# Normalising stages of a two-layer decoder: second norm's factor taken from the first variance, both roots together, scale and weight in one instruction

## The chip, the core and the metric

One core of a Trainium2 chip runs the whole program in a single launch. The metric is device time in microseconds. The profiled execution's span is from the first to the last instruction on that core.

## The reference, cut to what matters

The program is a decoder of two layers over 2 x 1024 tokens of width 256, in f32. Each layer is self-attention, cross-attention to a short context and a mixture of eight experts; each sublayer works on a layer norm of the residual stream. Three places matter here, where a second norm follows the first directly, or a weighted rms norm stands before the experts:

```python
def _layernorm(x, axis=-1, eps=1e-05):
    m = jnp.mean(x, axis=axis, keepdims=True)
    v = jnp.var(x, axis=axis, keepdims=True)
    return (x - m) / jnp.sqrt(v + eps)
...
x = x + _L0_ffn_ref(_layernorm(x, axis=-1), ...)     # inside: mu, var, (x - mu) * rsqrt(var + LN_EPS) once more
...
def _rmsnorm(x, w):
    rms = jax.lax.rsqrt(jnp.mean(xf * xf, axis=-1, keepdims=True) + EPS)
    return (xf * rms).astype(x.dtype) * w
...
h = x + _attention(_rmsnorm(x, ln1_w), wq, wk, wv, wo)   # x is a layer norm's result
h = h + _moe(_rmsnorm(h, ln2_w), gate_w, w1, w2, w3)
```

The result of a layer norm has mean 0 and variance v / (v + eps). A second norm of it, layer or rms, therefore has the factor sqrt(v + eps) / sqrt((1 + eps) v + eps^2), which needs only the first variance v.

## The kernel before

The program alternates attention stages (a0, a1, a3, a4, a5), expert stages (e2, e6) and token stages (t0 to t6); between two stages all engines meet at a barrier. All token stages are built by one function, `token_stage`. It walks over eight chunks of 256 tokens (CT = 2 tiles of 128). Its work is a pipeline of three steps, written out per engine by `in_stages`: in step c an engine's `front` is chunk c, its `middle` chunk c-1 and its `back` chunk c-2. Every engine runs its own list in order, and semaphores join them.

For one chunk the work is, in order:

- SP loads the attention's rows into one of two buffers (L532), from chunk 2 on.
- TensorE multiplies them by the output weights into psY (L642; this product is called y here, 8 instructions for a chunk, 32 in t4).
- VectorE adds psY to the residual rows (L836, `y_free`), takes `bn_stats` and `bn_aggr` of them (`moments`, L810, L813), and ScalarE takes the root (`root`, L696); VectorE inverts it (L824) and writes the normalised rows xn (L853 or L855, `normalise`).
- TensorE transposes xn into psX (L684), ScalarE copies that to xT (`turned_rows`, L758 or L761), and TensorE multiplies xT by the stage's projection weights (L665, L670) or by the router's weights (L674). In its own list TensorE does y of chunk c, then the projections of chunk c-2, then the transposes of chunk c-1.
- The projections of attention stages are emptied by ScalarE into an f32 and a bf16 part (L733, L735); VectorE makes the rest (L905), ScalarE casts it (L749), GpSimd subtracts for the third part (L484) and issues the stores (L488, L502). The router's logits are copied by VectorE (L944, `values`).

The stages differ by `norm`:

- "ln" (t0, t1, t3, t4): the above. The change leaves their instructions as they are.
- "ln_ln" (t2, before experts e2): xn is kept as Y (L702, ScalarE) and transposed for the router; VectorE takes the moments of xn, ScalarE a second root, VectorE a second pass to z (L874), which GpSimd stores to memory (L583) for the experts' gather. SP stores the new X (L558) after the addition; the next load stands behind that store in SP's list.
- "ln_rms" (t5, before self-attention a5): xn is kept as Y; VectorE takes the moments of xn, and two small products give the mean square (L816, L818); after the second root xn is scaled in place (L880), and only then transposed. In ScalarE's list the second root comes after the evictions of the chunk before.
- "rms" (t6, before experts e6): mean square by L816 and L818, then xn = row / rms (L853), a drain, and xn times the weight row (L861) over the whole chunk. GpSimd stores xn; the chain of SP's store and load is as in t2.

In t2 and t6 `values` copies the logits of chunk c-1 at the end of VectorE's step c, which waits for TensorE's router products of that chunk; these come after y of chunk c+1 in TensorE's list.

Of the kernel before, what the change touches and what calls it, by code (L numbers as in the profile page):

```python
# [88 lines left out]
def wait(eng, sem, value):  # L89

    if not isinstance(value, int) or value > 0:
        eng.wait_ge(sem, value)
# [220 lines left out]
def setup_stage(nc, G, x, context):  # L313
    with Stage(nc, "init") as st:
# [9 lines left out]
        with st.block() as block:  # L324
# [7 lines left out]
            def _(pool):  # L332
                for t in (G["ident"], mS, mT, G["sel16"]):
                    pool.memset(t[:], 0.0).then_inc(filled, 1)
                pool.memset(G["eps"][:], EPS)
                pool.memset(G["lower"][:], 1.0).then_inc(filled, 1)
                pool.memset(G["ones"][:], 1.0)
# [42 lines left out]
def token_stage(nc, G, tag, weights, *, norm, attn=None, resid=None, units=(), wide=None, heads_group=4, hd=16, outs=None,  # L380
# [13 lines left out]
    assert 2 * NU % RP == 0 and (NS <= 1 or NS % 2 == 0)  # L394
    passes = 1 if norm in ("ln", "rms") else 2
    dve_frees = [u >= n_units + n_rot for u in range(NU)]

    with Stage(nc, tag) as st:
# [14 lines left out]
        ms = st.sb("ms", [P, CT, 2])  # L413
        sd = st.sb("sd", [P, CT, 1])
        rs = st.sb("rs", [P, CT, 1])
        if NS:
# [25 lines left out]
        pu_ready, act_free, dve_free = st.sem("proj_ready"), st.sem("proj_free_act"), st.sem("proj_free_dve")  # L442
        keep_y = norm in ("ln_ln", "ln_rms")
        if keep_y:
            y_kept, kept_ready = st.sem("y_kept"), st.sem("kept_ready")
        parts_ready, rotated = st.sem("parts_ready"), st.sem("rotated")
# [74 lines left out]
        with st.block() as block:  # L521
# [98 lines left out]
            def _(pe):  # L620
# [9 lines left out]
                def step(first, front, back):  # L630
# [46 lines left out]
                    if front:  # L677
                        c, p, r = front
                        pe.wait_ge(xn_ready, c + 1)

                        wait(pe, xT_ready, c - 1)
                        for t in range(CT):
                            for k in range(KD):
                                mm = pe.transpose(psX[p][:, t, k, :], xn[p][:, t, k * P:(k + 1) * P], G["ident"][:])  # L684
                        mm.then_inc(turned, 1)
# [4 lines left out]
            def _(act):  # L690
                def root(front, q):

                    c, p, r = front
                    act.wait_ge(var_ready, c * passes + q + 1)
                    src = mv[:, :, 1:2] if not (norm == "rms" or (norm == "ln_rms" and q)) else ms[:, :, 1:2]
                    act.activation(sd[:], src, ACT.Sqrt, bias=G["eps"][:]).then_inc(sd_ready, 1)  # L696

                def keep(front):

                    c, p, r = front  # L700
                    act.wait_ge(xn_ready if norm == "ln_ln" else kept_ready, c + 1)
                    act.activation(G["Y"][:, bass.ds(c * CT, CT), :], xn[p][:], ACT.Copy).then_inc(y_kept, 1)  # L702

# [62 lines left out]
                def step(front, middle, back):  # L766
                    in_parts = NS and wide is None
                    if front:
                        root(front, 0)
                    if back and in_parts and not rope:  # L770
                        second_part(back)
                    if front and keep_y:
                        keep(front)
                    if middle:
                        projections(middle)
                    if front and passes == 2:
                        root(front, 1)
                    if back and rope:
# [18 lines left out]
            def _(dve):  # L797
# [22 lines left out]

                def inverse_root(c, q):

                    dve.wait_ge(sd_ready, c * passes + q + 1)
                    dve.reciprocal(rs[:], sd[:])  # L824
                    dve.drain()

                def row_of(c, t):
                    return resid[:, bass.ds(c * CT + t, 1), :].rearrange("p t d -> p (t d)")
# [13 lines left out]
                def normalise(front):  # L842

                    c, p, r = front
                    inverse_root(c, 0)
                    wait(dve, turned, c - 1)
                    if norm == "rms":
                        wait(dve, z_out[p], r * 16)
                    if norm == "ln_ln":
                        wait(dve, y_kept, c - 1)  # L850
                    for t in range(CT):
                        if norm == "rms":
                            ins = dve.tensor_scalar(xn[p][:, t, :], row_of(c, t), rs[:, t, :], None, ALU.mult)  # L853
                        else:
                            ins = dve.tensor_scalar(xn[p][:, t, :], row_of(c, t), mv[:, t, 0:1], rs[:, t, :],  # L855
                                                    ALU.subtract, ALU.mult)
                    if norm == "ln":
                        ins.then_inc(xn_ready, 1)
                    elif norm == "rms":
                        dve.drain()  # L860
                        dve.tensor_tensor(xn[p][:], xn[p][:], ln2s[:].unsqueeze(1).broadcast_to([P, CT, D]), ALU.mult).then_inc(xn_ready, 1)  # L861
                    else:
                        ins.then_inc(kept_ready if norm == "ln_rms" else xn_ready, 1)
                        dve.drain()
                        moments(lambda t: xn[p][:, t, :], norm == "ln_rms")

                def normalise_again(front):

                    c, p, r = front
                    inverse_root(c, 1)  # L870
                    if norm == "ln_ln":
                        wait(dve, z_out[p], r * 16)
                        for t in range(CT):
                            ins = dve.tensor_scalar(z[p][:, t, :], xn[p][:, t, :],  # L874
                                                    mv[:, t, 0:1], rs[:, t, :], ALU.subtract, ALU.mult)
                        ins.then_inc(z_ready, 1)
                    else:
                        dve.wait_ge(y_kept, c + 1)
                        for t in range(CT):
                            ins = dve.tensor_scalar(xn[p][:, t, :], xn[p][:, t, :], rs[:, t, :], None, ALU.mult)  # L880
                        ins.then_inc(xn_ready, 1)
# [66 lines left out]
                def step(front, middle, back):  # L948
# [1742 lines left out]
def decoder(nc, A, out):  # L2691
# [23 lines left out]
    with Stage(nc, "g") as g:  # L2715
# [11 lines left out]
        G["zerosb"] = g.sb("zerosb", [P, 512], BF16)  # L2727
        G["eps"], G["tick"] = g.sb("eps", [P, 1]), g.sb("tick", [1, 1])
        G["ctx_keys"] = [g.sb(f"ctx_keys{l}", [P, 2, HEADS // 4, 2, B, SC], BF16) for l in range(2)]
# [137 lines left out]
```

## Time and profile before

| | us |
|---|---|
| median of 3 runs | 2716.7 |
| lowest and highest | 2716.07, 2718.21 |
| profiled execution, span | 2717.2 |
| mean granted TensorE clock over the span | 0.900 |
| busy: PE, DVE, ACT, POOL | 2370.1, 1606.5, 1134.0, 1024.0 |

PE is TensorE's matmuls, PEld its weight loads, DVE VectorE, ACT ScalarE, POOL GpSimd, SP the queue of transfers; an engine's name with a q is its sequencer. A timeline row has start, duration, engine, line, operation, output and inputs, shape, the number of like instructions merged in the row, and in brackets the idle time of the engine ahead of it with what ended it. Granted clock 1.00 is 2.4 GHz, 0.50 is 1.2 GHz. Stages t2, t5 and t6 lie at about 581 to 636, 1896 to 1983 and 2383 to 2432 us.

### The profile page before, as it was taken

To read this page: it belongs to the slowest core of one execution; us is meant where nothing else is said; L and a number is where in the kernel's file an instruction comes from. 1 tells how busy PE (TensorE), PEld (TensorE's weight loads), DVE (VectorE), ACT (ScalarE), POOL (GpSimd) and SP (SyncE) were. 2 spreads that over 40 slices of the span, in tenths; PEclk is the share of its full clock that TensorE was granted. 3 is DMA by queue.
4 is the path that set the end of the run, shared out by engine and by line. 5 is a ranking of instruction groups with operands and counts; after the bars stand their busy time and mean duration, and the time that the engine had idled before them with its cause. 6 is when DMAs were issued, how large, how long until landed. Compare 5 with 4: busy or idle time off the path is not lost. (4 is left out here: it accounts for less than half of the span.)

```text
span 2717.2 us, 44857 instructions
## 1 busy us (share of the span) xinstructions
PE 2370.1 (87%) x16084; PEld 1261.6 (46%) x16088; DVE 1606.5 (59%) x2652; ACT 1134.0 (42%) x2058; POOL 1024.0 (38%) x799
## 2 busy tenths in 40 slices
PE   6688998776997996999999999967869999959998
PEld 5533335235986772333333333732612222247887
DVE  5778874665433335666666663355769999563222
ACT  3435665331102332444444444233537777812221
POOL 3621003312442114777777777121530000015665
PEclk8879999567998998999999999965969999969999
DMA  4422212437995563222222221433431211046665
GB/s 146 134 77 57 70 32 86 99 89 212 348 338 168 194 222 104 85 71 86 83 67 90 82 70 52 156 101 76 136 97 34 64 33 37 13 121 186 186 199 144
DMA packets 233133, 315.50 MB, mean 116 GB/s; under 512 B 56837, under 2 KB 173855, under 8 KB 232446
## 3 DMA queue, kind: packets, MB, share of 16 engines
q1 hardware_dynamic: 191692, 240.91, 27.9%
q0 software_dynamic: 35232, 66.39, 10.2%
q10 hardware_dynamic: 6034, 5.89, 0.8%
q8 instruction: 107, 1.75, 0.3%
q14 instruction: 68, 0.56, 0.1%
HBM read 215.59 MB, written 96.83 MB: 115 GB/s over the span
## 5 line engine op out<-in xcount | busy, mean ns | idle before, releaser
L1731 ACT ACTIVATE a_probs<-a_cols 128x512 f32<-128x512 f32 (+3 forms) x896 | 445.3, 549 | 245.9 <-PE a_cols L1669 165.3
L1745 DVE TENSOR_REDUCE a_mxw<-a_rows 128x2 f32<-128x1024 f32 (+1 forms) x448 | 475.4, 1099 | 66.8 <-PE a_rows L1627 39.2
L2197 DVE TENSOR_REDUCE a_mxw<-a_rows 128x2 f32<-128x1024 f32 x248 | 303.5, 1224 | 198.7 <-PE a_rows L2008 196.1
L2176 ACT ACTIVATE a_probs<-a_cols 128x1024 f32<-128x1024 f32 x256 | 262.0, 1025 | 257.7 <-PE a_cols L2053 239.9
L1989 POOL TENSOR_TENSOR a_sums<-a_sums,a_probs 128x1024 f32<-128x1024 f32 x128 | 309.6, 2419 | 97.2 <-ACT a_probs L2176 84.6
L2501 PE MATMUL e_psU<-e_xT,e_w 128*128 128x128 f32 (+1 forms) x1472 | 252.8, 331 | 9.7 <-issue 6.3
L2501 PEld LDWEIGHTS e_psU<-e_xT,e_w 128*128 128x128 f32 x1472 | 229.3, 195 | 30.9 <-issue 9.9
L1989 POOL TENSOR_TENSOR a_sums<-a_probs 128x1024 f32<-128x1024 f32 x64 | 150.2, 2348 | 85.4 <-ACT a_probs L2176 85.4
L1591 POOL DMA_DIRECT2D attn_scratch<-a_on x40 | 19.1, 485 | 420.5 <-DVE a_on L1783 420.3
L1669 PE MATMUL a_cols<-a_qs,a_ks 50*128 50x512 bf16 (+7 forms) x1120 | 172.5, 361 | 4.4 <-ACT a_probs L1731 4.3
L2515 PE MATMUL e_psD<-e_w,e_h 128*128 128x256 f32 x736 | 173.7, 379 | 0.0
L1697 PE MATMUL a_out<-a_probs,a_vs 128*17 128x256 f32 (+4 forms) x2080 | 160.1, 382 | 0.2 <-ACT a_probs L1731 0.2
L2515 PEld LDWEIGHTS e_psD<-e_w,e_h 128*128 128x128 f32 x736 | 134.7, 190 | 15.5
L2049 PE MATMUL a_cols<-g_first_rows 64*128 64x512 f32 x512 | 133.6, 600 | 0.0
L2049 PE MATMUL a_cols<-a_qf,a_kf 64*128 64x512 f32 x512 | 133.1, 598 | 0.1
L2067 PE MATMUL a_out<-a_probs,g_last_on 128*64 128x512 f32 x512 | 124.0, 605 | 0.0
L2067 PE MATMUL a_out<-a_probs,a_vs 128*64 128x512 f32 x512 | 123.8, 605 | 0.0
L1627 PE MATMUL a_rows<-a_ks,a_qs 48*128 48x512 bf16 (+3 forms) x560 | 105.1, 374 | 20.4 <-DVE a_mxw L1745 19.7
L665 PE MATMUL t_psP<-t_xT,t3w_wf 128*128 128x256 f32 x512 | 115.1, 386 | 5.6 <-ACT t_xT L758 5.6
L1669 PE MATMUL a_cols<-g_first_q,g_first_k 48*128 48x512 bf16 (+7 forms) x672 | 108.0, 384 | 10.5 <-DMA g_first_q<-a_nparts 8.6
L1310 ACT ACTIVATE a_probs<-a_cols 77x512 f32<-77x512 f32 x128 | 69.0, 588 | 111.2 <-PE a_cols L1272 111.2
L2672 DVE TENSOR_TENSOR e_h<-e_psU,e_gated 128x256 f32<-128x256 f32 x92 | 39.1, 425 | 125.6 <-PE e_psU L2501 125.6
(323 smaller groups left out, 3848.2 us busy)
## 6 DMA issues: line engine op xcount, KB each, us to landing
e_w<-in_w SPq DMA_DIRECT2D x46, 1024.0 KB
e_w<-in_w SPq DMA_DIRECT2D x69, 512.0 KB
qk_wide_scratch<-t_f SPq DMA_DIRECT2D x32, 512.0 KB
a_qs<-q_scratch SPq DMA_DIRECT2D x216, 64.0 KB, 2.3
vw_scratch<-t_v SPq DMA_DIRECT2D x8, 1040.0 KB
g_first_rows<-attn_scratch SPq DMA_DIRECT2D x32, 256.0 KB, 3.2
qk_wide_bf_scratch<-t_fb POOLq DMA_DIRECT2D x32, 256.0 KB, 3.0
g_first_rows<-attn_wide_scratch SPq DMA_DIRECT2D x8, 1024.0 KB, 5.5
```

The costliest lines, as they stand in the source:

```text
L665: mm = pe.matmul(psP[slot][:, 0:C], wfs[:, k, m * P:(m + 1) * P], xT[p][:, k, :], start=(k == 0), stop=(k == KD - 1))
L1669: return pe.matmul(dst[e][:, 0:512 - c0], ks[p][rows, kind, hp, i // 4, i % 4 * P:(i % 4 + 1) * P], qs[p][rows, kind, hp, w, c0:512], star ...
L1697: mm = pe.matmul(psO[32 * h:32 * h + VC, a:b], vs[p][:, i, h, :], pr[ug % RING][:, h, a:b], start=i == 0, stop=ug + 1 == unit_end[w] and p ...
L1731: act.activation(pr[ug % RING][:, 2 * hp + e, c0:512], psC[(2 * at + e) % 3][:, 0:512 - c0], ACT.Exp, scale=scale).then_inc(ex_done, 1)
L1745: dve.tensor_reduce(mxw[w][:, a, hp, :, t % 4:t % 4 + 1], src[:, :, 0:n], AX.X, ALU.max).then_inc(s_free, 1)
L1989: pool.tensor_tensor(acc[:], acc[:] if n else pr[i - 1][:], pr[i][:], ALU.add).then_inc(added, 1)
L2049: pe.matmul(dst[:, h, :], kf[p][rows, i * P:(i + 1) * P], qf[p][rows, queries], start=True, stop=False)
L2067: mm = pe.matmul(psO[w][64 * h:64 * (h + 1), :], vs[p][:, i, (hd + 1) * h:(hd + 1) * h + hd], pr[i][:, h, :], start=(i == 0), stop=(i == Q ...
L2176: act.activation(pr[i][:], psC[i % 2][:], ACT.Exp, scale=scale).then_inc(ex_done, 1)
L2197: dve.tensor_reduce(mxw[:, j % 2, :, j // 2:j // 2 + 1], src[:], AX.X, ALU.max).then_inc(s_free, 1)
L2501: mm = pe.matmul(psU[n % 4][:, 0:R], ws[i][:, k, m * P:(m + 1) * P], xT[p][:, k, :], start=(k == 0), stop=(k == KD - 1))
L2515: mm = pe.matmul(psD[t][:], h[p][:, m, t * P:(t + 1) * P], w2s[i][:, m, :], start=(m == 0), stop=(m == NF - 1))
```

## The change

It has these parts:

- For "ln_ln" and "ln_rms", ScalarE takes two roots from the first variance at once, sqrt(v + eps) and sqrt((1 + eps) v + eps^2); a new tile holds eps^2, set by a memset in the set-up stage. VectorE inverts both in one instruction. The second moments, the second wait for ScalarE and the copy L702 are gone.
- "ln_ln": VectorE multiplies root one by inverse two (`second_of_first`), writes the first norm straight to Y, from where TensorE transposes it; ScalarE makes z from Y with that factor, two instructions of one tile each (`second_norm`), after the wait for the store of z of two chunks before. VectorE waits ahead of its reciprocal for z of the chunk before.
- "ln_rms": VectorE writes xn directly with the second inverse root, signals it, then writes Y with the first.
- "rms": scale and weight in one `scalar_tensor_tensor` for each tile.
- t2 and t6: the logits of chunk c-2 are copied in step c, between the moments and the reciprocal.

```diff
@@ setup_stage
                 pool.memset(G["eps"][:], EPS)
+                pool.memset(G["eps2"][:], EPS * EPS)
@@ token_stage
-    passes = 1 if norm in ("ln", "rms") else 2
+    n_roots = 1 if norm in ("ln", "rms") else 2
...
-        sd = st.sb("sd", [P, CT, 1])
-        rs = st.sb("rs", [P, CT, 1])
+        sd = st.sb("sd", [P, CT, n_roots])
+        rs = st.sb("rs", [P, CT, n_roots])
+        second_of_first = st.sb("second_of_first", [P, CT, 1]) if norm == "ln_ln" else None
@@ tensor
-                                mm = pe.transpose(psX[p][:, t, k, :], xn[p][:, t, k * P:(k + 1) * P], G["ident"][:])
+                                row = G["Y"][:, c * CT + t, k * P:(k + 1) * P] if norm == "ln_ln" else xn[p][:, t, k * P:(k + 1) * P]
+                                mm = pe.transpose(psX[p][:, t, k, :], row, G["ident"][:])
@@ scalar
-                    act.wait_ge(var_ready, c * passes + q + 1)
-                    src = mv[:, :, 1:2] if not (norm == "rms" or (norm == "ln_rms" and q)) else ms[:, :, 1:2]
-                    act.activation(sd[:], src, ACT.Sqrt, bias=G["eps"][:]).then_inc(sd_ready, 1)
-
-                def keep(front):
+                    act.wait_ge(var_ready, c + 1)
+                    src = ms[:, :, 1:2] if norm == "rms" else mv[:, :, 1:2]
+                    ins = act.activation(sd[:, :, 0:1], src, ACT.Sqrt, bias=G["eps"][:])
+                    if n_roots == 2:
+                        ins = act.activation(sd[:, :, 1:2], src, ACT.Sqrt, bias=G["eps2"][:], scale=1.0 + EPS)
+                    ins.then_inc(sd_ready, 1)
+
+                def second_norm(front):
 
                     c, p, r = front
-                    act.wait_ge(xn_ready if norm == "ln_ln" else kept_ready, c + 1)
-                    act.activation(G["Y"][:, bass.ds(c * CT, CT), :], xn[p][:], ACT.Copy).then_inc(y_kept, 1)
+                    act.wait_ge(xn_ready, c + 1)
+                    wait(act, z_out[p], r * 16)
+                    for t in range(CT):
+                        ins = act.activation(z[p][:, t, :], G["Y"][:, c * CT + t, :], ACT.Copy, scale=second_of_first[:, t, :])
+                    ins.then_inc(z_ready, 1)
...
-                    if front and keep_y:
-                        keep(front)
+                    if front and norm == "ln_ln":
+                        second_norm(front)
                     if middle:
                         projections(middle)
-                    if front and passes == 2:
-                        root(front, 1)
@@ vector
-                def inverse_root(c, q):
-
-                    dve.wait_ge(sd_ready, c * passes + q + 1)
+                def inverse_roots(c):
+
+                    dve.wait_ge(sd_ready, c + 1)
+                    if norm == "ln_ln":
+                        wait(dve, z_ready, c)
                     dve.reciprocal(rs[:], sd[:])
                     dve.drain()
...
+                        for t in range(CT):
+                            ins = dve.scalar_tensor_tensor(xn[p][:, t, :], row_of(c, t), rs[:, t, :], ln2s[:], ALU.mult, ALU.mult)
+                        ins.then_inc(xn_ready, 1)
+                        return
                     if norm == "ln_ln":
-                        wait(dve, y_kept, c - 1)
...
+                        dve.tensor_tensor(second_of_first[:], sd[:, :, 0:1], rs[:, :, 1:2], ALU.mult)
+                    else:
+                        for t in range(CT):
+                            ins = dve.tensor_scalar(xn[p][:, t, :], row_of(c, t), mv[:, t, 0:1], rs[:, t, n_roots - 1:n_roots],
                                                     ALU.subtract, ALU.mult)
                         ins.then_inc(xn_ready, 1)
...
+                    if n_roots == 2:
+                        for t in range(CT):
+                            ins = dve.tensor_scalar(G["Y"][:, c * CT + t, :], row_of(c, t), mv[:, t, 0:1], rs[:, t, 0:1],
+                                                    ALU.subtract, ALU.mult)
...
+                    if back and "gate" in has:
+                        values(back)
                     if front:
                         normalise(front)
...
-                    if front and passes == 2:
-                        normalise_again(front)
-                    if middle and n_rows_units:
+                    if middle and n_rows_units and "gate" not in has:
                         values(middle)
```

## Rows read from the trace of the kernel before

**Rows 1.** Busy time by stretch: t2's loop, t5, t6's loop, t1.

```profile
core 0: us, PE busy (x) PEld busy (x) DVE busy (x) ACT busy (x) POOL busy (x), PEclk, DMA share, GB/s
...
585.30:627.50 42.20, 30.49 (x133) 24.88 (x132) 32.31 (x118) 12.05 (x28) 4.41 (x6) 0.78 0.41 125
...
1924.50:1959.30 34.80, 31.30 (x144) 24.96 (x142) 29.66 (x81) 20.40 (x57) 23.62 (x25) 1.00 0.52 152
...
2387.20:2422.40 35.20, 29.08 (x129) 24.92 (x129) 25.68 (x89) 5.65 (x13) 4.34 (x6) 0.74 0.48 150
...
441.90:462.00 20.10, 20.02 (x102) 17.04 (x101) 16.16 (x46) 14.53 (x35) 11.33 (x13) 1.00 0.44 132
```

**Rows 2.** Timeline of t2: first addition, one chunk, last addition.

```profile
585.25 0.69 DVE L836 TENSOR_TENSOR g_X<-t_psY,g_X 128x512 f32<-128x512 f32 x1 [5.83 <-PE t_psY L642]
...
597.06 0.69 DVE L836 TENSOR_TENSOR g_X<-t_psY,g_X 128x512 f32<-128x512 f32 x1
...
599.60 0.73 DVE L855 TENSOR_SCALAR t_xn<-g_X,t_mv,t_rs 128x256 f32<-128x256 f32 x2 [0.15 <-issue]
...
600.43 0.75 DVE L810 BATCH_NORM_STATS2 t_stats<-t_xn 128x6 f32<-128x256 f32 x2
...
601.75 1.99 PE L642 MATMUL t_psY<-t2w_wo,g_first_rows 128*128 128x256 f32 x8 [0.71 <-DMA g_first_rows<-attn_scratch]
...
602.11 0.73 DVE L874 TENSOR_SCALAR t_z<-t_xn,t_mv,t_rs 128x256 f32<-128x256 f32 x2
...
607.84 3.78 PE L642 MATMUL t_psY<-t2w_wo,g_first_rows 128*128 128x256 f32 x8 [0.32 <-DMA g_first_rows<-attn_scratch]
...
627.49 0.69 DVE L836 TENSOR_TENSOR g_X<-t_psY,g_X 128x512 f32<-128x512 f32 x1
```

**Rows 3.** Durations by line, in ns, minimum/median/maximum.

```profile
L696 ACT ACTIVATE t_sd<-t_mv,g_eps x56: 287/296/321, 27.0 to 1961.1; 128x2 f32<-128x2 f32 x56
...
L761 ACT ACTIVATE t_xT<-t_psX,t5w_fscale x8: 474/474/474, 1906.6 to 1968.2; 128x256 f32<-128x256 f32 x8
...
L816 DVE TENSOR_TENSOR t_ms<-t_mv x16: 160/161/1189, 1904.2 to 2424.4; 128x2 f32<-128x2 f32 x16
```

**Rows 4.** Timeline of t5: start, one chunk, end.

```profile
1902.21 0.73 DVE L855 TENSOR_SCALAR t_xn<-g_X,t_mv,t_rs 128x256 f32<-128x256 f32 x2
...
1905.86 0.66 PE L684 MATMUL t_psX<-g_ident,t_xn 128*128 128x128 f32 x4 [4.30 <-DVE t_xn L880]
...
1915.21 0.66 PE L684 MATMUL t_psX<-g_ident,t_xn 128*128 128x128 f32 x4
...
1946.19 2.12 POOL L484 TENSOR_TENSOR g_last_parts<-t_r,g_last_parts 128x1024 bf16<-128x1024 f32 x1 [2.42 <-ACT g_last_parts L749]
...
1947.23 1.59 PEld L670 LDWEIGHTS t_psP<-t5w_wv,t_xT 128*128 128x128 f32 x8 [0.44 <-ACT t_parts L735]
...
1949.95 0.66 PE L684 MATMUL t_psX<-g_ident,t_xn 128*128 128x128 f32 x4 [0.73 <-DVE t_xn L880]
...
1953.65 1.06 ACT L749 ACTIVATE t_parts<-t_r 128x1024 bf16<-128x1024 f32 x1 [0.81 <-DVE t_r L905]
...
1962.60 1.06 ACT L749 ACTIVATE g_last_parts<-t_r 128x1024 bf16<-128x1024 f32 x1 [1.16 <-DVE t_r L905]
...
1967.50 0.66 PE L684 MATMUL t_psX<-g_ident,t_xn 128*128 128x128 f32 x4 [0.73 <-DVE t_xn L880]
...
1971.91 0.38 ACT L733 ACTIVATE t_f<-t_psP 128x256 f32<-128x256 f32 x1 [1.33 <-DMA k_scratch<-g_last_parts]
```

**Rows 5.** Timeline of t6: additions and one first pass.

```profile
2387.21 0.69 DVE L836 TENSOR_TENSOR g_Y<-t_psY,g_Y 128x512 f32<-128x512 f32 x1 [5.86 <-PE t_psY L642]
...
2403.24 0.69 DVE L836 TENSOR_TENSOR g_Y<-t_psY,g_Y 128x512 f32<-128x512 f32 x1
...
2406.24 0.61 DVE L853 TENSOR_SCALAR t_xn<-g_Y,t_rs 128x256 f32<-128x256 f32 x2
...
2422.44 0.69 DVE L836 TENSOR_TENSOR g_Y<-t_psY,g_Y 128x512 f32<-128x512 f32 x1
```

**Rows 6.** Timeline of the set-up: first products.

```profile
10.23 2.42 PE L1019 MATMUL c_psK<-cw_ctxT,cw_wk 128*128 128x154 f32 x8 [10.23 <-DMA cw_bv<-in_bv]
```

More of the change, by code:

```diff
@@ L442, in token_stage @@
         pu_ready, act_free, dve_free = st.sem("proj_ready"), st.sem("proj_free_act"), st.sem("proj_free_dve")
-        keep_y = norm in ("ln_ln", "ln_rms")
-        if keep_y:
-            y_kept, kept_ready = st.sem("y_kept"), st.sem("kept_ready")
         parts_ready, rotated = st.sem("parts_ready"), st.sem("rotated")
@@ L690, in _, with root @@
             def _(act):
-                def root(front, q):
+                def root(front):
                     c, p, r = front
-                    act.wait_ge(var_ready, c * passes + q + 1)
-                    src = mv[:, :, 1:2] if not (norm == "rms" or (norm == "ln_rms" and q)) else ms[:, :, 1:2]
-                    act.activation(sd[:], src, ACT.Sqrt, bias=G["eps"][:]).then_inc(sd_ready, 1)
-                def keep(front):
-                    c, p, r = front
-                    act.wait_ge(xn_ready if norm == "ln_ln" else kept_ready, c + 1)
-                    act.activation(G["Y"][:, bass.ds(c * CT, CT), :], xn[p][:], ACT.Copy).then_inc(y_kept, 1)
+                    act.wait_ge(var_ready, c + 1)
[5 more added lines that the diff above has]
+                def second_norm(front):
+                    c, p, r = front
+                    act.wait_ge(xn_ready, c + 1)
[3 more added lines that the diff above has]
+                    ins.then_inc(z_ready, 1)
                 def projections(middle):
@@ L768, in step @@
                     if front:
-                        root(front, 0)
+                        root(front)
                     if back and in_parts and not rope:
                         second_part(back)
-                    if front and keep_y:
-                        keep(front)
+                    if front and norm == "ln_ln":
+                        second_norm(front)
                     if middle:
                         projections(middle)
-                    if front and passes == 2:
-                        root(front, 1)
                     if back and rope:
@@ L844, in normalise @@
                     c, p, r = front
-                    inverse_root(c, 0)
+                    inverse_roots(c)
                     wait(dve, turned, c - 1)
@@ L848, in normalise @@
                         wait(dve, z_out[p], r * 16)
+                        for t in range(CT):
+                            ins = dve.scalar_tensor_tensor(xn[p][:, t, :], row_of(c, t), rs[:, t, :], ln2s[:], ALU.mult, ALU.mult)
+                        ins.then_inc(xn_ready, 1)
+                        return
                     if norm == "ln_ln":
-                        wait(dve, y_kept, c - 1)
[L851 to L855, printed above, removed]
+                        dve.tensor_tensor(second_of_first[:], sd[:, :, 0:1], rs[:, :, 1:2], ALU.mult)
+                    else:
+                        for t in range(CT):
+                            ins = dve.tensor_scalar(xn[p][:, t, :], row_of(c, t), mv[:, t, 0:1], rs[:, t, n_roots - 1:n_roots],
@@ L856, in normalise @@
                                                     ALU.subtract, ALU.mult)
-                    if norm == "ln":
                         ins.then_inc(xn_ready, 1)
[L859 to L865, printed above, removed]
@@ L867, in normalise_again @@
-                def normalise_again(front):
-                    c, p, r = front
-                    inverse_root(c, 1)
-                    if norm == "ln_ln":
[L872 to L880, printed above, removed]
+                    if n_roots == 2:
+                        for t in range(CT):
+                            ins = dve.tensor_scalar(G["Y"][:, c * CT + t, :], row_of(c, t), mv[:, t, 0:1], rs[:, t, 0:1],
+                                                    ALU.subtract, ALU.mult)
@@ L2727, in decoder @@
         G["zerosb"] = g.sb("zerosb", [P, 512], BF16)
-        G["eps"], G["tick"] = g.sb("eps", [P, 1]), g.sb("tick", [1, 1])
+        G["eps"], G["eps2"], G["tick"] = g.sb("eps", [P, 1]), g.sb("eps2", [P, 1]), g.sb("tick", [1, 1])
         G["ctx_keys"] = [g.sb(f"ctx_keys{l}", [P, 2, HEADS // 4, 2, B, SC], BF16) for l in range(2)]
```

## The prediction

> **What bounds the kernel now.** I read the granted clock and busy shares by stage first, then the timeline of the three stages that the change touches, then single lines. A view over the whole span says little here: the expert stages and attention are left as they are. So the question is what sets the pace inside t2 (double layer norm), t5 (layer norm, then rms norm) and t6 (rms norm), eight chunks of 256 tokens each. [rows 1] gives the four stretches that I use: in t2 VectorE is busy 32.31 of 42.20 us and TensorE runs at a granted 0.78; in t6 it is 25.68 of 35.20 at 0.74; in t5 TensorE is busy 31.30 of 34.80 at 1.00. The fourth is t1, a plain layer norm stage with no second norm, busy on TensorE all the time at 1.00.
>
> In t2 one chunk is one serial chain on VectorE with two visits to ScalarE for a root. In [rows 2] the reader should see the addition at 597.06, the first normalising pass (L855) ending at 600.33, the second norm's moments beginning at 600.43, and the second pass (L874) only at 602.11. The output product y is done long before its addition: the additions of chunks 0 and 7 start at 585.25 and 627.49, seven steps of 6.03 us, so the y that starts at 601.75 and ends at 603.74 is added at 597.06 + 12.06 = 609.1, 5.4 later. In t6 the same count gives 2387.21 to 2422.44, seven steps of 5.03 [rows 5]. In t5 the transposes of chunks 1 to 7 start from 1915.21 to 1967.50, six steps of 8.72; in a typical one TensorE waits 0.73 for the second pass (L880) and 0.44 for a bank that ScalarE empties late, since its copy to Y stands ahead of those evictions [rows 4].
>
> **t2, part by part.** Gone from VectorE: moments of xn, second reciprocal and second pass, all from 600.33 on [rows 2]. Gone from ScalarE: the copy to Y and the late root. Added to VectorE: one 128x2 product, 0.16 where nothing blocks it (as L816, [rows 3]); its reciprocal is four wide instead of two, for which I count nothing (bound: another such small instruction, 0.16). Added before it: the second root, behind the first on ScalarE. A root takes 0.296 [rows 3]; back to back it costs between nothing and 0.30, and I take 0.2, as part of it overlaps. The logits' copies move into the wait for the roots, so they leave the chain; without that cover they cost 0.16 each, the size of a small instruction. Drain behind a pass: 0.10 (600.33 to 600.43). So VectorE's step becomes 3.27 (597.06 to 600.33) + 0.2 + 0.16 + 0.10 = 3.7.
>
> What is late next? Three things near 3.7. First, the load loop: the load for chunk c+2 stands on SP behind the store that waits for chunk c's addition. From the addition at 597.06 to the start of the y whose load it let go is 4.69 (601.75), y itself 1.99 [rows 2]: 6.7 for two chunks, 3.35 each; with y at 3.78, as at 607.84 at the lower clock, 8.5, so 4.25 each. Second, ScalarE is in order: the roots of chunk c stand behind xT of chunk c-1, which waits for transposes that TensorE does after y of c. While y was early that was free; with y just in time it is on the path. Third, TensorE itself: at 2.4 GHz it fits, at 1.2 GHz it does not. The two passes that make z go to ScalarE, whose scaled 128x256 eviction took 0.474 [rows 3], 0.95 for two. VectorE now waits for z of the chunk before, ahead of its reciprocal; that is most of a step old by then, so hidden, and up to 0.95 if it isn't. ScalarE waits for the store of z of two chunks before, with xT and the next roots queued behind it; the store has two steps for 256 KB, and a load of that size was in within 4.69. Stretch t1 is the nearest whole stage: 20.1 us for five chunks, 4.0 each, at a clock of 1.00 [rows 1]. I take 4.1: 42.2 - 7 x 4.1 = 13.5 gained. Bounds: 3.7 gives 16.3, 4.9 gives 7.9.
>
> **t5.** Here xn is made straight from the first variance, and Y after it. The second moments, their two products and L880 leave the path to the transposes. For chunk 0 that is 1902.94 to 1905.86 [rows 4], less 0.2 for the extra root and some of it lost while y of chunk 2 runs at the low clock: 2.3. After that TensorE needs 8.72 - 0.73 - 0.44 = 7.5 per chunk of its own. But a second loop comes close: ScalarE may evict chunk c only when the stores of chunk c-2 have landed. At the end of the stage this wait shows itself: the cast at 1962.60 ends at 1963.66 and its stores release the eviction at 1971.91, 8.2 later [rows 4]. From there it is some 0.6 until a bank is free (an estimate from the 0.474 of L761) and 2.0 for the v products (weight loads 1.59, and about 0.4 for the last product, an estimate); then 4.6 to the end of that chunk's own cast: now it is 5.5, from the end of v at 1949.2 to 1954.71, and 0.9 of it is the second pass with its drains (an estimate from the 0.73 of L855). That is 15.4 for two chunks, 7.7 each. I take 7.8: 6 x (8.72 - 7.8) = 5.5. The tail gives 1.1 back, as the last landing is then no longer as early against the transposes (1971.91 - 1967.50 = 4.4 now, 5.5 by the loop). t5 gains 2.3 + 5.5 - 1.1 = 6.7. Bounds: 7.5 per chunk gives 8.5, 8.4 gives 3.1.
>
> L816 shows what GpSimd can do to VectorE: 0.16 in the median and 1.189 at most [rows 3], the long ones inside subtractions like the one of 2.12 us on GpSimd at 1946.19 [rows 4]. These products go away. The Trainium skill (SBUF — State Buffer, "SBUF: two separate sides") says that VectorE and GpSimd share one port pair as a lock: a VectorE instruction with two SBUF inputs, or in a mode that uses both ports, waits for the GpSimd one to end. The trace agrees for L816. For the new Y pass, which would stand inside L484, the rule would add up to 2.1 to VectorE's step if that pass uses both ports; VectorE is idle for 5.1 of 34.8 us there [rows 1] and loses work besides, so by the rule t5 loses perhaps 0.2 per chunk, 1.2 in all.
>
> **t6.** Two passes and a product become two instructions with two tensors. From the addition at 2403.24 to the first pass at 2406.24 is 3.00 [rows 5] and stays. For the new pair: the two-tensor addition of the same 512 columns takes 0.69 and two one-tensor passes of 256 take 0.73 [rows 2]; I take 0.75, with bounds 0.69 and 1.38 (each half as dear as a whole one). The logits' copies go into the root's wait. Drain 0.10: 3.85. The load loop, the order on ScalarE and the clock act as in t2, and the first steps run at the low clock in the trace now, so I take 4.3: 35.2 - 7 x 4.3 = 5.1. Bounds: 3.85 gives 8.3, 4.7 gives 2.3.
>
> **The rest.** A 128x1 memset in the set-up stage is counted at nothing: the first products there wait until 10.23 for a transfer [rows 6]; uncovered it would be 0.1 at most, an estimate from the other small instructions. Stage tails after the last addition in t2 and t6 I leave at nothing (bound: 2 us gained in both).
>
> **Sum.** 13.5 + 6.7 + 5.1 = 25.3. The page gives the span, 2717.2, which lies among the three runs (2716.07 to 2718.21, median 2716.7), so I add nothing around it: 2691.9, called 2692.
>
> **The rivals.**
> (a) *The low clock returns in t2 and t6.* For: both run at 0.74 to 0.78 now, and at the low clock y takes 3.78 and TensorE's chunk no longer fits. Against: t1, as dense as t2 would be, held 1.00. At 4.7 per chunk in both: 9.3 + 6 + 2.3 = 17.6, 2699.6. The Trainium skill (TensorE: Matmul & The Clock Gate, "A second HAM failure mode: psum-queue depth-cycling") tells of a kernel whose short, frequent waits between matmul groups made the clock go back and forth; [rows 1] shows that for t2 and t6 before the change.
> (b) *The clock holds in all three.* 3.75 in t2, 3.9 in t6: 16.0 + 6.7 + 7.9 = 30.6, 2686.6. For: t1. Against: t6 starts from half-clock products.
> (c) *t5's stores keep its old pace.* Landing later under denser traffic, 8.72 stays: only 2.3 - 1.1 of t5 is left, so 25.3 - 5.5 = 19.8, 2697.4. Against: the landing wait shows only once, at the end.
> (d) *Slower: TensorE stays at 1.2 GHz in t5.* Its 7.5 of work per chunk would be 15, 7.2 over the forecast; from four of eight chunks at that clock on (25.3 / 7.2 = 3.5) the gain is eaten; with six, 2717.2 - 25.3 + 43 = 2735. For: t2 and t6 are partly at that level now. Against: t5 is at 1.00 [rows 1], and the change makes it denser.
> (e) *The steps are shortened where nothing waits for them:* loads set the pace in t2 and t6 and stores in t5, and only t5's start is gained, 2716. Against: in t2 a y is ready 5.4 before its addition.
>
> **How the numbers follow.** Forecast 0.58, (b) 0.17, (a) 0.14, (c) 0.06, (d) 0.03, (e) 0.02. What a measurement here can tell from no change is about 0.2%, 5.4 us. All but (d) and (e) are faster: 0.95; same 0.02; slower 0.03. The bounds of the three stages added up give 2684 with all best (33.1) and 2704 with all worst (13.3); with up to 2 more for the tails and one end hardly reached with the other two, the range is 2682 to 2703.
>
> **What would show it.** Right: seven additions in t2 about 4 us apart, a y that starts when its load lands and just ahead of its addition; transposes in t5 that follow the v products with no wait, 7.8 apart; one instruction kind instead of L853 and L861, 0.75 for two. Wrong: granted clock under 0.8 in t2's loop, an addition that waits for y by over 1 us, roots that start late after VectorE's moments are ready, or evictions in t5 that wait for stores in every chunk.

## The result and the profile after

The changed kernel took 2688.0 us in the median of 4 runs (2681.9 to 2692.3) against 2717.5 for the kernel before on the same chip, ratio 0.9888 with a 95% interval of 0.9871 to 0.9904. On another chip it was 2687.4 against 2720.9, again 0.9888 (0.9868 to 0.9907). That is 29.5 and 33.5 saved where 25.3 were forecast; 2692 was 4.0 too high, and the measured time lies nearer to rival (b), 2686.6.

Each stage begins with a table load on ScalarE, so the distance between these loads is a stage's length, and the distance between the starts of VectorE's additions is its step. Profile before against profile after, us:

| stage | before | after | saved | seven steps before | seven steps after | steps after |
|---|---|---|---|---|---|---|
| t2 | 55.2 | 39.5 | 15.7 | 42.2 | 28.2 | 3.57 5.01 5.35 3.56 3.56 3.56 3.59 |
| t5 | 87.2 | 78.4 | 8.8 | 59.5 | 50.0 | 4.13 7.45 7.34 8.63 7.35 7.78 7.36 |
| t6 | 48.7 | 40.4 | 8.2 | 35.2 | 27.8 | 3.93 3.90 4.08 3.97 3.97 3.97 3.97 |

The three stages save 32.7 of the 37.0 between the two spans (2717.2 and 2680.2); the profile after is of the fastest of its four runs. The rest of the program moves by itself from run to run. Attention stage a0, which the change leaves alone, took 303.8 before and 297.7 after, and between 297.6 and 303.6 in the twelve profiles of the experiments. All but the three stages together took 2526.0 before, 2521.8 after, and 2522.3 to 2535.8 in those twelve. So two spans can differ by some 14 us for reasons outside the change, and stages are what I compare.

Busy time by stretch of the changed kernel, the same loops as [rows 1]: t2 between first and last addition, a part of t5, t6 between its additions.

```profile
core 0: us, PE busy (x) PEld busy (x) DVE busy (x) ACT busy (x) POOL busy (x), PEclk, DMA share, GB/s
579.30:607.50 28.20, 23.56 (x123) 20.17 (x121) 19.38 (x74) 12.09 (x33) 4.41 (x6) 0.88 0.59 186
1900.00:1935.00 35.00, 32.08 (x153) 26.99 (x151) 31.63 (x61) 20.20 (x55) 26.25 (x28) 1.00 0.62 186
2357.90:2385.50 27.60, 22.37 (x128) 18.24 (x126) 22.02 (x80) 5.65 (x13) 4.34 (x6) 1.00 0.62 190
```

The granted clock rose from 0.78 to 0.88 in t2 and from 0.74 to 1.00 in t6. VectorE's work in t2's loop fell from 32.31 to 19.38. Now t2's timeline after, the answer to [rows 2]: a y that comes late, then a whole step.

```profile
584.85 2.99 PE L641 MATMUL t_psY<-t2w_wo,g_first_rows 128*128 128x256 f32 x8 [1.36 <-DMA g_first_rows<-attn_scratch]
...
587.88 0.69 DVE L842 TENSOR_TENSOR g_X<-t_psY,g_X 128x512 f32<-128x512 f32 x1 [1.54 <-PE t_psY L641]
...
590.40 0.60 ACT L764 ACTIVATE t_xT<-t_psX 128x512 f32<-128x512 f32 x1 [3.12 <-PE t_psX L684]
590.89 0.29 ACT L696 ACTIVATE t_sd<-t_mv,g_eps 128x2 f32<-128x2 f32 x1
...
593.23 0.69 DVE L842 TENSOR_TENSOR g_X<-t_psY,g_X 128x512 f32<-128x512 f32 x1 [0.78 <-PE t_psY L641]
...
594.01 0.75 DVE L814 BATCH_NORM_STATS2 t_stats<-g_X 128x6 f32<-128x256 f32 x2
...
594.84 0.25 DVE L817 BATCH_NORM_AGGREGATE t_mv<-t_stats 128x2 f32<-128x6 f32 x2
595.00 0.21 DVE L934 COPY g_logits<-t_psP 128x8 f32<-128x8 f32 x2
595.12 0.29 ACT L696 ACTIVATE t_sd<-t_mv,g_eps 128x2 f32<-128x2 f32 x1
595.33 0.28 ACT L698 ACTIVATE t_sd<-t_mv,g_eps 128x2 f32<-128x2 f32 x1
595.64 0.18 DVE L830 RECIPROCAL t_rs<-t_sd 128x4 f32<-128x4 f32 x1 [0.43 <-ACT t_sd L698]
...
595.89 0.16 DVE L860 TENSOR_TENSOR t_second_of_first<-t_sd,t_rs 128x2 f32<-128x2 f32 x1
595.97 0.73 DVE L868 TENSOR_SCALAR g_Y<-g_X,t_mv,t_rs 128x256 f32<-128x256 f32 x2
...
596.74 0.91 ACT L707 ACTIVATE t_z<-g_Y,t_second_of_first 128x256 f32<-128x256 f32 x2 [1.13 <-DVE g_Y L868]
...
596.79 0.69 DVE L842 TENSOR_TENSOR g_X<-t_psY,g_X 128x512 f32<-128x512 f32 x1
```

From 593.23 to 596.79 the reader sees VectorE's whole chain, 3.56, with one real wait in it: the roots, partly covered by the copies (0.21). The next addition follows with no wait for y. Above it is the other kind of step: a y whose load ends 1.36 late and which runs mostly at half clock (2.99), an addition that waits 1.54 for it, and roots at 590.89 that stand behind xT.

Timeline of t5 after, the answer to [rows 4].

```profile
1883.09 0.66 PE L684 MATMUL t_psX<-g_ident,t_xn 128*128 128x128 f32 x4 [1.77 <-DVE t_xn L863]
1883.58 1.89 PE L641 MATMUL t_psY<-t5w_wo,g_first_rows 128*128 128x256 f32 x8
...
1890.49 0.60 PE L684 MATMUL t_psX<-g_ident,t_xn 128*128 128x128 f32 x4
...
1902.34 2.62 DVE L868 TENSOR_SCALAR g_Y<-g_X,t_mv,t_rs 128x256 f32<-128x256 f32 x2
1902.69 2.12 POOL L483 TENSOR_TENSOR g_last_parts<-t_r,g_last_parts 128x1024 bf16<-128x1024 f32 x1 [1.14 <-ACT g_last_parts L755]
1903.92 0.38 ACT L739 ACTIVATE t_f<-t_psP 128x256 f32<-128x256 f32 x1 [1.31 <-DMA k_scratch<-t_parts]
...
1904.63 1.99 PE L669 MATMUL t_psP<-t5w_wv,t_xT 128*128 128x256 f32 x8 [1.02 <-ACT t_parts L741]
...
1919.05 0.38 ACT L739 ACTIVATE t_f<-t_psP 128x256 f32<-128x256 f32 x1 [0.47 <-DMA k_scratch<-t_parts]
...
1935.63 0.38 ACT L739 ACTIVATE t_f<-t_psP 128x256 f32<-128x256 f32 x1 [1.91 <-DMA k_scratch<-t_parts]
...
1938.93 1.06 PE L684 MATMUL t_psX<-g_ident,t_xn 128*128 128x128 f32 x4
```

Transposes no longer wait for a second pass. What is late instead is the landing of k stores: 1.31, 0.47 and 1.91, at every second chunk. Timeline of t6 after, the answer to [rows 5]: first, a middle and the last addition, and the new pair.

```profile
2357.75 0.69 DVE L842 TENSOR_TENSOR g_Y<-t_psY,g_Y 128x512 f32<-128x512 f32 x1 [5.51 <-PE t_psY L641]
...
2369.66 0.69 DVE L842 TENSOR_TENSOR g_Y<-t_psY,g_Y 128x512 f32<-128x512 f32 x1
...
2372.66 0.88 DVE L856 SCALAR_TENSOR_TENSOR t_xn<-g_Y,t_rs,t6w_ln 128x256 f32<-128x256 f32 x2
...
2373.64 0.69 DVE L842 TENSOR_TENSOR g_Y<-t_psY,g_Y 128x512 f32<-128x512 f32 x1
...
2385.56 0.69 DVE L842 TENSOR_TENSOR g_Y<-t_psY,g_Y 128x512 f32<-128x512 f32 x1
```

### The profile page after: what moved, and what is told of

Read it like the earlier page. It is cut to its first block and busy times, and to the rows that moved or that the text cites. A ratio compares the mean times of both kernels' runs of the same rounds, so it can differ in the third digit from the quotient of the medians.

```text
span 2680.2 us, 44681 instructions
## 1 busy us (share of the span) xinstructions
PE 2346.6 (88%) x16084; PEld 1248.4 (47%) x16088; DVE 1578.5 (59%) x2540; ACT 1132.0 (42%) x2058; POOL 1023.8 (38%) x800
```

## The experiments

Every stage length below comes from one profile. Ratios are against the kernel before on the same chip, with 95% intervals.

**The parts alone.** In these three kernels one stage has the changed code and all other token stages the old (`token_stage_before`). The calls are shortened here:

```diff
-  token_stage(nc, G, "t5", ...); token_stage(nc, G, "t6", ...)
+  token_stage_before(nc, G, "t5", ...); token_stage_before(nc, G, "t6", ...)   # t2 only; likewise t5 only, t6 only
```

> The new code in t2 alone; all other token stages as before. Theory: each stage's gain is its own. From the two profiles t2 goes from 55.2 us (its first table load to that of the next stage) to 39.5, so this kernel is 15.7 faster, about 2701, and t5 and t6 keep 87.2 and 48.7. Rival: part of t2's gain is a state of the clock that earlier or later stages set, or run-to-run change: then t2 is over 42, or another stage moves by over 2 us against the kernel before.

> The new code in t5 alone. Theory: t5 goes from 87.2 to 78.4 (8.8 faster, about 2708), with evictions that wait for the landing of the k stores at every second chunk and a Y pass of 2.6 us inside the GpSimd subtraction; the step from the transposes of chunk 1 to those of chunk 7 is 48.4. Rival: the start's gain (4.7 of the 8.8) came from a lucky clock in one run; then t5 is 80 to 82.

> The new code in t6 alone. Theory: t6 goes from 48.7 to 40.5 (8.2 faster, about 2709), seven steps of 3.97 at a granted clock of 1.00. Rival: the low clock that t6 showed before the change returns in part of the runs; then steps of 4.5 or more where it does, and t6 of 43 to 46.

| | median | ratio | stage, before to this |
|---|---|---|---|
| t2 only | 2703.1 | 0.9943 (0.9921 to 0.9965) | 55.2 to 38.4 |
| t5 only | 2712.1 | 0.9977 (0.9963 to 0.9990) | 87.2 to 77.5 |
| t6 only | 2715.0 | 0.9989 (0.9974 to 1.0004) | 48.7 to 41.9 |

Each stage shortens by itself, by 16.8, 9.7 and 6.8, and in each kernel the two stages left alone stay within 0.4 of their old lengths. No part is seen to depend on another. Of the rivals, one showed in part: t6 alone had one step of 4.79 at the low clock, but its other steps were 3.97 to 4.28. The medians show less, 14.4, 5.4 and 2.5, which is 22.3 together against 29.5 for the whole. Each stage's gain lies inside its interval, but all three medians lie on the short side. In these three profiles the rest of the program took 0.9 to 6.9 longer than in the profile before, so change from run to run can hide as much; that it is the reason is not shown.

**What does the blocked Y pass cost?** Without t5's pass to Y, so that t6 adds to old rows and the output is not the program's:

```diff
-                    if n_roots == 2:
+                    if norm == "ln_ln":
```

> The changed kernel without the instructions that write Y in t5 (so the residual that t6 reads there is an old one). Theory one: the Y pass, 2.6 us while GpSimd subtracts, delays the v copies and with them the next chunk; without it t5 gains 2 to 4 us over its 78.4. Theory two: the landing of the stores, 8.2 after the cast, sets the pace at every second chunk, so the pass hides behind it and t5 moves by under 1 us.

2690.3, ratio 0.9910 (0.9889 to 0.9930); t5 took 79.8, no less than the 78.4 with the pass. Its first six steps between transposes are 7.40, 7.55, 8.82, 7.35, 7.79 and 7.36, and with the pass 7.40, 7.35, 8.63, 7.35, 7.78 and 7.36. The evictions wait for the same stores, from the timeline of this kernel:

```profile
1906.17 0.38 ACT L739 ACTIVATE t_f<-t_psP 128x256 f32<-128x256 f32 x1 [1.50 <-DMA k_scratch<-t_parts]
...
1938.01 0.38 ACT L739 ACTIVATE t_f<-t_psP 128x256 f32<-128x256 f32 x1 [2.03 <-DMA k_scratch<-t_parts]
```

So the blocked pass (2.62 in place of 0.73) lies off the path.

**The place of the logits' copies.**

```diff
-                    if back and "gate" in has:
-                        values(back)
...
-                    if middle and n_rows_units and "gate" not in has:
+                    if middle and n_rows_units:
                         values(middle)
```

> The changed kernel with the logits' copies of t2 and t6 back at the end of VectorE's step, where they wait for the gate products of the chunk before, and so for the y that stands ahead of those on TensorE. Theory one, their new place is part of the gain: with y only just in time, VectorE cannot start the next addition before the gate products that follow that y (0.95) are done and copied (0.2), so steps go from 3.56 to about 4.2 in t2 and from 3.97 to about 4.6 in t6; seven steps each give 4.5 and 4.5, so about 2697 against 2688 of the changed kernel. Theory two, the copies lay under another wait anyway and only the removed second moments and passes count: steps unchanged, 2688.

2696.3, ratio 0.9922 (0.9897 to 0.9948): 8 above the changed kernel's median on another chip, with intervals that overlap. Stage t2 took 42.4 and t6 44.2, each longer than in any profile of the changed stage with the copies in the new place (37.0 to 41.1 for t2, 40.4 to 42.7 for t6). At full clock the place is worth little, steps of 3.70 to 3.76 in t2 and 4.12 in t6, so 0.15 to 0.2 and not the 0.6 of theory one. The rest comes in steps with the low clock. In t6's timeline of this kernel the gate products take 1.72 instead of 0.95 and stand behind a slow y; both copies wait for them, and the addition for the copies:

```profile
2388.57 1.72 PE L673 MATMUL t_psP<-t6w_gate,t_xT 128*128 128x8 f32 x8
...
2389.47 0.17 DVE L934 COPY g_logits<-t_psP 128x8 f32<-128x8 f32 x1 [0.20 <-PE t_psP L673]
2390.32 0.17 DVE L934 COPY g_logits<-t_psP 128x8 f32<-128x8 f32 x1 [0.69 <-PE t_psP L673]
2390.58 0.69 DVE L842 TENSOR_TENSOR g_Y<-t_psY,g_Y 128x512 f32<-128x512 f32 x1
```

That step was 5.19; three of t6's seven were 4.60 to 5.51. In five profiles with t6's code unchanged from the changed kernel there were none, none, one, one and two of such a size. Theory one holds in its direction, by another sum, and on one profile.

**The one instruction of t6.**

```diff
-                            ins = dve.scalar_tensor_tensor(xn[p][:, t, :], row_of(c, t), rs[:, t, :], ln2s[:], ALU.mult, ALU.mult)
+                            dve.tensor_scalar(xn[p][:, t, :], row_of(c, t), rs[:, t, :], None, ALU.mult)
+                        dve.drain()
+                        dve.tensor_tensor(xn[p][:], xn[p][:], ln2s[:].unsqueeze(1).broadcast_to([P, CT, D]), ALU.mult)
```

> The changed kernel with t6's pair of two-tensor instructions (0.88) put back to two passes and a product (0.61, 0.08, 0.69 = 1.38), the logits' copies staying in the root's wait. Theory one, VectorE's own chain sets t6's step: 3.97 + 0.5 = 4.5, seven steps 3.5, stage t6 at 43.9 in place of 40.4, total about 2691. Theory two, the one instruction gave nothing and the stage's gain comes from the copies and from the clock: t6 stays at 40.4. Theory three, the longer step leaves TensorE more idle and its clock falls as before the change: steps near 4.9 and t6 at 47 to 48.

2693.8, ratio 0.9917 (0.9892 to 0.9941). Five of the steps are 4.41 to 4.47, so 0.50 more, as theory one has it: pass, product and next addition, from this kernel's timeline:

```profile
2392.40 0.61 DVE L856 TENSOR_SCALAR t_xn<-g_Y,t_rs 128x256 f32<-128x256 f32 x2
2393.09 0.69 DVE L858 TENSOR_TENSOR t_xn<-t_xn,t6w_ln 128x512 f32<-128x512 f32 x1
2393.87 0.69 DVE L842 TENSOR_TENSOR g_Y<-t_psY,g_Y 128x512 f32<-128x512 f32 x1
```

The other two are 6.11 and 5.55, at the low clock (granted 0.50 from 2369.72 to 2379.96) as in theory three, and t6 took 46.9.

**t5's landing wait.** SP issues the k stores of chunks 0 to 3, with a semaphore of their own that evictions wait for too.

```diff
-                    eng.dma_start(dst, src).then_inc(f_out[b], 16)
+                    if not (k_on_sp and c < NC // 2 and i >= 2):
+                        eng.dma_start(dst, src).then_inc(f_out[b], 16)
...
+                    if front and k_on_sp and front[0] >= NC // 2:
+                        k_stores(sp, chunk(front[0] - NC // 2))
```

> The changed kernel with t5's stores of k for chunks 0 to 3 issued by SP instead of GpSimd (the same transfers; GpSimd is left the subtraction, q and v). Theory one, steps of t5 longer than 7.35 are evictions that wait for k of two chunks before to land: stores start 1.5 earlier, the waits of 1.31 and 0.47 ahead of chunks 3 and 5 go, the first steps are all 7.35, and t5 goes from 78.4 to about 76.7; the third wait (1.91, chunk 4's own stores, still on GpSimd) stays. Theory two, what is late is the transfers themselves and not their issue: the waits stay and t5 is at 78.4. The total moves by under 2 us either way, so the trace decides.

2689.4, ratio 0.9890 (0.9869 to 0.9912). t5 took 75.2, less than in any of eight profiles with these stores on GpSimd (76.3 to 78.9). The first two waits were 0.54 and 0.33, now for q; the third, for the k of chunk 4, stayed at 1.19. Once more, with the products of zeros of the next experiment:

> The changed kernel with the two edits that shortened a stage together: t5's k stores of chunks 0 to 3 on SP, and products of zeros in TensorE's waits of t2 and t6. Theory one, the gains add and the zeros are what keeps the clock: t2 again without a step over 4.1 (37), t6 40, t5 75 to 76, a profile some 4 to 6 under that of the changed kernel and a median some 4 under it when both are timed on the same chip. Theory two, the clock of t2 held by chance in the run with zeros: steps of 5 return in t2 here, and the total equals the changed kernel's.

2689.7, ratio 0.9890 (0.9873 to 0.9907), t5 78.3: here the waits for q were 0.78 and 2.43, in this kernel's timeline

```profile
1915.85 0.39 ACT L763 ACTIVATE t_f<-t_psP 128x256 f32<-128x256 f32 x1 [0.78 <-DMA q_scratch<-t_parts]
...
1932.94 0.38 ACT L763 ACTIVATE t_f<-t_psP 128x256 f32<-128x256 f32 x1 [2.43 <-DMA q_scratch<-t_parts]
```

An earlier issue moves the wait to another transfer and does not reliably shorten it. What delays a landing was not settled.

**The clock in t2 and t6.** Products of zeros into a spare bank of PSUM, the memory that TensorE writes its sums to, where TensorE waits:

```diff
+                        if spare is not None and c >= 2:
+                            zero_products(pe, G, spare[:], 6 if c == 2 else 1)
                         pe.wait_ge(o_ld[p], 16 * (r + 1))
...
+                        if spare is not None and c == 0:
+                            zero_products(pe, G, spare[:], 8)
                         pe.wait_ge(xn_ready, c + 1)
```

> The changed kernel with products of zeros into a spare bank where TensorE waits in t2 and t6: 8 ahead of the first transposes, 6 ahead of the y of chunk 2, one ahead of each later y. Theory one, the low clock from 585.6 to 593 in t2 follows TensorE's idle stretch before it (busy 0.81 of 4.0 from 581 to 585): with that stretch filled the clock stays at 1.00, all seven steps of t2 are 3.56 and those of t6 3.97, t2 36.4 in place of 39.5, total 2 to 5 under the changed kernel's 2688. Theory two, the clock falls all the same and the added products only delay y: t2 at 40 or more, total 2688 to 2691.

2686.5, ratio 0.9899 (0.9865 to 0.9932); t2 37.0, t6 40.0. That alone shows nothing, since the changed kernel itself did as well when it ran again beside the combination:

> The changed kernel itself once more, beside the combination on one chip. Theory one: 2685 to 2691, ratio 0.988 to 0.990, with one or two steps near 5 in t2 at the low clock (stage t2 at 39 to 41) and t5 at 78. Theory two, the clock of t2 falls only now and then: t2 at 37 here.

Here t2 took 37.0 with six steps of 3.55 to 3.56, one of 4.05 and no zeros, which is theory two; this time t6 had the slow step, 5.83, where y's load came 1.77 late. From that kernel's busy time by stretch, and from its timeline, first t2's y of chunk 2, then t6's slow step:

```profile
2365.00:2369.00 4.00, 3.44 (x20) 2.91 (x20) 3.09 (x11) 0.92 (x3) 0.84 (x2) 1.00 0.65 197
2369.00:2373.00 4.00, 2.42 (x6) 1.98 (x7) 2.48 (x11) 0.80 (x2) 0.66 (x2) 0.63 0.66 203
```

```profile
583.66 1.99 PE L641 MATMUL t_psY<-t2w_wo,g_first_rows 128*128 128x256 f32 x8 [1.40 <-DMA g_first_rows<-attn_scratch]
...
2370.57 3.41 PE L641 MATMUL t_psY<-t6w_wo,g_first_rows 128*128 128x256 f32 x8 [1.77 <-DMA g_first_rows<-attn_scratch]
...
2374.02 0.69 DVE L842 TENSOR_TENSOR g_Y<-t_psY,g_Y 128x512 f32<-128x512 f32 x1 [1.84 <-PE t_psY L641]
```

So a late load alone does not bring the low clock: t2's y waited 1.40 here, a little more than the 1.36 ahead of the slow y above, and ran at full clock. Two more runs for the clock, the first of the same kernel with zeros, the second with only the early ones:

> The changed kernel with the products of zeros of the run before, one more look at the clock: with them, four looks at a stage (t2 and t6 in two profiles) showed no step at the low clock; without them 8 of 12 did. Theory one, the zeros keep the clock up: t2 at 37 with steps of 3.56 and t6 at 40 with steps of 3.97 again. Theory two, chance: at least one stage here has a step of 4.7 or more and is 1 to 4 longer. The total cannot tell them apart.

> The changed kernel with only the early products of zeros: 8 ahead of the first transposes and 6 ahead of the y of chunk 2, none later. Theory one, what matters is TensorE's idle stretch at the start of the stage: t2 at 37 and t6 at 40, no step at the low clock. Theory two, the single products in the later waits matter, or nothing does: a later step of t2 (5.1, as the sixth and seventh in two earlier runs) or of t6 at the low clock.

The first took 2685.2, ratio 0.9884 (0.9843 to 0.9925), t2 37.2, t6 40.5; the second 2685.1, 0.9884 (0.9845 to 0.9922), t2 38.1, t6 40.0. Timeline of t2 in the first run with zeros (the one of 2686.5), the gap ahead of chunk 2 filled; then that run's busy time by stretch, from the first rise of the clock to the last addition, in t2 and in t6:

```profile
581.71 1.67 PE L169 MATMUL t_spare<-g_zerosb 128*128 128x512 bf16 x7
...
583.99 1.46 PE L169 MATMUL t_spare<-g_zerosb 128*128 128x512 bf16 x6
585.54 1.99 PE L644 MATMUL t_psY<-t2w_wo,g_first_rows 128*128 128x256 f32 x8
```

```profile
579.50:605.40 25.90, 24.90 (x145) 20.13 (x147) 19.39 (x74) 12.34 (x33) 4.41 (x6) 1.00 0.65 204
2361.30:2387.50 26.20, 24.53 (x142) 19.63 (x144) 20.73 (x78) 5.66 (x13) 4.34 (x6) 1.00 0.65 201
```

With zeros no step of t2 or t6 reached 4.7 in four profiles, which is eight stages (the longest was 4.50); without them 8 of 12 stages had such a step (t2 and t6 with the copies in the new place, the kernel with two passes in t6 among them). The granted clock says the same: from its first rise to the last addition it stayed at 1.00 in all eight stages with zeros, fell to 0.50 in each of those 8, and stayed in the other 4. So the zeros keep the clock up, as theory one has it where they ran again. That the early ones are enough rests on one profile; two stages without a drop could be chance. The 4.50 is a step of that profile, at a granted 1.00: y of chunk 2 stands behind the zeros themselves. In the profiles the zeros are worth some 1.4 per stage (means of 37.5 against 39.0 in t2, 40.2 against 41.5 in t6); the medians (2685.1 to 2689.7 with zeros, 2687.4 and 2688.0 without) do not separate it. No version here is measurably faster than the changed kernel.

## Why the prediction came out as it did

The mechanism was right in the main: VectorE's and ScalarE's second norm lay on the path in all three stages, and each stage shortened on its own. The sum was too small, because all three stage terms were. Beside the profiled pair, the means over all profiles with a stage's code in changed form are t2 39.0 (6 profiles), t5 77.7 (8) and t6 41.5 (5), against 55.2, 87.3 and 48.7 over those with the old code: 16.2, 9.6 and 7.1, in sum some 33. Of the signs of being wrong, two showed, in single steps of t2: an addition that waited 1.54 for y, and roots that stood behind xT.

- **t2, 13.5 forecast, 15.7 in the pair.** The additions of the step held: the second root started 0.21 behind the first (0.2 taken), the product was 0.16, the wide reciprocal 0.18 against 0.17. The step is 3.56 where 3.7 was worked out. What I put on top, 4.1 instead of 3.7, for loads, the order on ScalarE and the clock, does not fall on every step: five of seven steps paid nothing, two paid 1.5 and 1.8, so the mean was 4.03 (14.0 in place of 13.5). That this mean lies so near 4.1 is luck of the one execution; over the six profiles it is 3.63 to 4.10. The larger miss, 1.4, is the tail after the last addition, 9.0 before and 7.6 now, which I left at nothing and bounded at 2 for both stages; the start gave the last 0.3.
- **t5, 6.7 forecast, 8.8 in the pair, over the bound of 8.5.** Three of its terms were off, two of them against each other. The start gave 4.7, not 2.3: from the stage's begin to the first transposes 10.1 became 7.3, and from there to the second 9.35 became 7.40, as the y behind the first transposes took 1.89 where the trace before has 3.31 (its line stands below), at the low clock and after a wait of 4.30 [rows 4]; the wait is 1.77 now. I had let the low clock eat part of the start; it went away with the wait: the granted clock fell to 0.50 there in all three profiles with t5's old code, and in none of the eleven with new code. The loop gave less: 48.4 for six steps between transposes, 8.07 each in place of 7.8, so 3.9 for 5.5. The landing wait that I saw once at the end of the trace before and reckoned as an even 7.7 is uneven: 7.35 where TensorE sets the pace, 7.8 to 10.0 where an eviction waits, and the 10.0 ends at the low clock (granted 0.50 from 1937.38 to 1944.21). The tail gave 0.3 instead of taking 1.1.

```profile
1906.35 3.31 PE L642 MATMUL t_psY<-t5w_wo,g_first_rows 128*128 128x256 f32 x8
```

- **t6, 5.1 forecast, 8.2 in the pair.** The new pair took 0.88, not 0.75, and against 1.38 gave 0.50 a step. The step of 3.85 worked out is 3.97, by that 0.13. Mis-sized was the allowance: 4.3 for a clock that I expected to be low in the first steps, and it was 1.00 throughout the seven. The loop gave 7.4 for 5.1, start and tail the other 0.8. With a slow step now and then the mean is 7.1.
- **The Y pass.** Blocked it is: 2.62 to 2.64 beside a subtraction of 2.12, and 0.73 in chunks 0 and 1, where none runs yet. The rule cited ahead, of the Trainium skill (SBUF — State Buffer, "SBUF: two separate sides"), is that a VectorE instruction which needs the shared port pair waits until GpSimd's has ended. The trace agrees: the passes at 1902.34 end 0.15 after the subtraction. The 1.2 that t5 would have lost by it did not come: without the pass the stage was no shorter.
- **The rivals.** (b), that the clock holds in all three, came true in t6 of the profile after, in t5 up to its last step and in five of seven steps of t2. Over all profiles 8 of 12 stages of t2 and t6 had a slow step, so it does not hold as a rule, and that the total lies near its 2686.6 is in part luck: it has t5 at 6.7 and the tails at nothing. (a) was seen in single steps only. A part of (c) is there: stores delay t5 in three of its six steps, which are 1.3, 0.4 and 2.6 longer than 7.35 (the last also by the low clock), but its pace is 8.07 and not 8.72. What the Trainium skill tells with (a) (TensorE: Matmul & The Clock Gate, "A second HAM failure mode: psum-queue depth-cycling") is of a kernel whose clock goes back and forth with short, frequent waits between groups of matmuls. The trace before agrees as to back and forth, with a y of 1.99 and the next of 3.78 [rows 2], and the zeros, which fill the waits, kept it from falling; that one wait of 1.36 brought a drop and one of 1.40 none stays unexplained.

## What to carry to other kernels

When the chain of one engine sets a loop's pace, add up the shortened chain instruction by instruction, and take that sum itself for the steps at full clock; put what loads and the clock may cost on single steps, not on all of them, and give the start and the tail of the stage terms of their own. A shorter chain also shortens TensorE's waits, and so can raise its clock: look at what the low clock cost before as part of what can be gained. A small copy that waits for another engine's products is best put under a wait that is there anyway, where a slow product does not reach the next step.

## What the runs showed of the hardware

- Two roots one behind the other on ScalarE take 0.21 more than one, start to start, though each has a duration of 0.28 to 0.29.
- One instruction with a scalar and two tensors on 128x256 f32 took 0.44 (two in 0.88), against 0.61 for two passes with one tensor and 0.69 for one 128x512 product.
- Behind loads that came 1.36 and 1.77 late the mean granted clock over y was 0.64 and 0.58, and y took 2.99 and 3.41 instead of 1.99; this came in some executions of the same code and not in others: behind a load 1.40 late y took 1.99.
- Products of zeros in TensorE's waits kept the granted clock at 1.00 in eight of eight stages; without them it fell in 8 of 12.
